# Down-projection tiles loaded ahead, the last block's turns spread, and fewer second-half values from staging

**Profile.** How to read it: one execution, slowest core, us unless ns; L and a number is a source line. 1 busy time by engine, 2 the same in 40 slices (tenths; PEclk the granted TensorE clock), 3 DMA queues, 4 the chain that set the end, 5 groups by cost and what they waited for, 6 DMA issues and landing times.

```text
span 1693.5 us, 34915 instructions; the slowest of 8 cores (1688.5 to 1693.5 us)
## 1 busy us (share of the span) xinstructions
PE 1654.9 (98%) x11373; PEld 851.3 (50%) x11373; DVE 992.6 (59%) x2196; ACT 786.5 (46%) x953; POOL 142.5 (8%) x284
## 2 busy tenths in 40 slices
PE   7999989999999999999999999999999999999998
PEld 4544545445555555555555555555555555554443
DVE  5444475647565756566656656575667466745433
ACT  3336676645445544554445444554445444532111
POOL 2111020012010001000100000000000010001000
PEclk9999999999999999999999999999999999999999
DMA  9799886499916562555346533654274516440521
GB/s 198 174 209 187 172 194 143 121 245 228 249 57 193 171 197 71 172 172 180 95 158 185 175 115 121 205 177 129 88 216 154 174 63 202 156 142 26 184 90 50
DMA packets 158190, 264.04 MB, mean 156 GB/s; under 512 B 14144, under 2 KB 79296, under 8 KB 156992
## 3 DMA queue, kind: packets, MB, share of 16 engines
q1 hardware_dynamic: 140960, 228.25, 44.2%
q0 software_dynamic: 14176, 23.07, 9.9%
q10 hardware_dynamic: 2880, 10.49, 2.1%
HBM read 251.79 MB, written 45.09 MB: 175 GB/s over the span
## 4 chain that ended last, share of the span: by engine, by line
PE 88%; DVE 5%; issue 3%; DMA 3%; ACT 1%; ACTq 0%; POOL 0%; DVEq 0%; SPq 0%; POOLq 0%
PE F L564 20%; PE F L546 18%; PE F L535 18%; PE O L514 12%; PE S L495 7%; PE F L456 4%; PE F L450 4%; PE tp L424 2%; PE O L450 1%; PE O L456 1%; PE O L535 1%; DMA wgu<-gu_bf 1%; DVE bnB L718 1%; DMA wk<-mk 1%; DVE th L866 1%
## 5 line engine op out<-in xcount | busy, mean ns | idle before, releaser
L652 ACT ACTIVATE E<-S 128x2048 bf16<-128x2048 f32 x256 | 480.5, 1877 | 521.0 <-PE S L497 520.3
L546 PE MATMUL F<-x2T,wgu 128*128 128x512 bf16 x1536 | 363.5, 380 | 0.0
L564 PE MATMUL F<-wd_sb,hT 128*128 128x512 bf16 x1536 | 348.8, 379 | 0.0
L535 PE MATMUL F<-x2T,wgu 128*128 128x512 bf16 x1440 | 342.2, 380 | 3.8 <-DMA wgu<-gu_bf 3.8
L514 PEld LDWEIGHTS O<-vt,E 128*128 128x128 bf16 x4096 | 270.5, 98 | 115.8 <-issue 3.2
L514 PE MATMUL O<-vt,E 128*128 128x128 bf16 x4096 | 310.6, 219 | 1.1 <-DVE y L753 1.0
L564 PEld LDWEIGHTS F<-wd_sb,hT 128*128 128x128 bf16 x1536 | 144.5, 98 | 172.4 <-issue 15.7
L535 PEld LDWEIGHTS F<-x2T,wgu 128*128 128x128 bf16 x1440 | 127.7, 98 | 199.4 <-issue 69.1
L546 PEld LDWEIGHTS F<-x2T,wgu 128*128 128x128 bf16 x1536 | 143.5, 98 | 142.1 <-issue 0.8
L764 DVE RECIPROCAL rsx<-accx 128x1 f32<-128x1 f32 x256 | 41.5, 162 | 273.6 <-ACT E L652 273.3
L774 DVE TENSOR_SCALAR vt<-vt,rsx 128x512 bf16<-128x512 bf16 x477 | 166.6, 350 | 49.9 <-DVE rsx L764 44.8
(11 more groups left out here) (99 smaller groups left out, 1215.3 us busy)
## 6 DMA issues: line engine op xcount, KB each, us to landing
wgu<-gu_bf SPq DMA_DIRECT2D x192, 512.0 KB, 4.3
vt<-v_d SPq DMA_DIRECT2D x477, 128.0 KB, 3.5
x<-x SPq DMA_DIRECT2D x32, 512.0 KB, 6.8
out<-x SPq DMA_DIRECT2D x31, 512.0 KB, 4.7
gu_bf<-gu POOLq DMA_DIRECT2D x24, 512.0 KB, 12.9
xl<-x ACTq DMA_DIRECT2D x20, 512.0 KB, 12.4
v_d<-vst SPq DMA_DIRECT2D x8, 1024.0 KB, 10.5
qk<-qk_d SPq DMA_DIRECT2D x14, 512.0 KB, 5.2
```

What stands on the lines that cost most here:

```text
L535: mm = t.matmul(bank[:, :], wgu[i % 4][:, 128 * dt:128 * (dt + 1)], x2T[n % 2][:, 512 * dt:512 * (dt + 1)], start=dt == 0, stop=dt == 7)
L546: mm = t.matmul(F[1][:, :], wgu[i % 4][:, 1024 + 128 * dt:1024 + 128 * (dt + 1)], x2T[n % 2][:, 512 * dt:512 * (dt + 1)], start=dt == 0, s ...
L564: mm = t.matmul(F[half][:, :], hT[:, 512 * ht + 128 * j:512 * ht + 128 * (j + 1)], wd[:, 1024 * ht + 512 * half:1024 * ht + 512 * (half + 1)],
L652: a.activation(to, S[:, :], AF.Exp, scale=0.125, accum_out=accx[:, K % 16:K % 16 + 1]).then_inc(act_exp, 1)
```

**Timings so far.**

| what | value |
|---|---|
| median of 3 runs | 1696.21 us |
| profiled execution, its own time | 1695.1 us |
| span of its slowest core | 1693.5 us (all cores 1688.5 to 1693.5) |
| TensorE matmul busy | 1654.9 us, 98% of the span |
| VectorE busy | 992.6 us, 59% |
| ScalarE busy | 786.5 us, 46% |
| GpSimd busy | 142.5 us, 8% |
| DMA, mean over the span | 156 GB/s; HBM 175 GB/s |

**Reference program.**

```python
def sandwich(x, Mq, Mk, Mv, w_gate, w_up, w_down):      # x: 16 x 2048 x 1024, f32
    # attention: 8 heads, 64 wide for q and k, 128 for v; softmax over the QUERY axis
    z = layernorm(x)
    q, k, v = heads(z @ Mq), heads(z @ Mk), heads(z @ Mv)
    att = softmax(q @ k.T / sqrt(64), axis=1)           # per head: axis of the 2048 rows as the
                                                        # reference reshapes them
    x = x + layernorm(merge(att @ v))                   # att is reshaped (B, C, H, C) before this
    # feed-forward: int32 weights times 1/127, hidden 3072
    z = layernorm(x)
    h = silu(z @ (w_gate / 127).T) * (z @ (w_up / 127).T)
    return x + layernorm(h @ (w_down / 127).T)
```

**Change tried.** The diff does three things. Ten of the 24 down tiles (WD_EARLY) are loaded in the last five steps before the feed-forward, two in each, as soon as TensorE has turned the last tile and finished the last key unit; `wd_sb` is placed where it overlaps the normalization's tiles and the query and key weights, and `hT` moves behind it. The other 14 are loaded one a slot in slots 1 to 14 of the first block. The order of the last 32 units becomes: queries and keys of block 6, values of block 6, queries and keys of block 7, values of block 7; the four tiles of block 7 are turned after units 33, 37, 41 and 45 instead of 33, 35, 37 and 38. DIRECT for the second half of the values falls from 27 to 22, so five more value tiles come from HBM. One turn of tile 7 in the ramp comes one unit later.

```diff
+WD_EARLY = 10
@@ slot_order
-    ahead += halves[0][:6] + [tp(6)] + halves[0][6:] + [tp(7)] + halves[1]
+    ahead += halves[0][:6] + [tp(6)] + halves[0][6:7] + [tp(7)] + halves[0][7:] + halves[1]
...
-    for pair in ((4, 5), (6, 7)):
-        units += [qk(blk, w, i) for blk in pair for w in range(2) for i in range(4)]
-        units += [val(blk, j, c) for blk in pair for j in range(4) for c in range(2)]
-
-    turn_at = {(1, 3, 5, 6)[j] + first: 20 + 4 * b + j for b, first in enumerate((0, 24, 32)) for j in range(4)}
+    for part in ((4, 5), (6,), (7,)):
+        units += [qk(blk, w, i) for blk in part for w in range(2) for i in range(4)]
+        units += [val(blk, j, c) for blk in part for j in range(4) for c in range(2)]
+
+    turn_at = {u: 20 + i for i, u in enumerate((1, 3, 5, 6, 25, 27, 29, 30, 33, 37, 41, 45))}
@@
-DIRECT = (8, 27)
+DIRECT = (8, 22)
@@ build
     wgu = [sb(f"wgu{i}", [128, 2048], BF16) for i in range(4)]
+    wd = sb("wd_sb", [128, NHT * 1024], BF16)
     hT = sb("hT", [128, NHT * 512], BF16)
-    wd = sb("wd_sb", [128, NHT * 1024], BF16)
@@ gpsimd
+            def load_wd(c):
+                g.dma_start(wd[:, 1024 * c:1024 * (c + 1)], wd_hbm[c, :, :]).then_inc(q_wd, 16)
...
                 for p in STEP_SLOTS[K]:
                     after_slot(p)
+                if K >= LEAD - WD_EARLY // 2:
+
+                    g.wait_ge(pe_slot, max(TP_AT[31], qk_slots(7, 1)[-1]) + 1)
+                    for c in range(2):
+                        load_wd(2 * (K - LEAD) + WD_EARLY + c)
...
-                if n == 0 and 1 <= u <= 20:
+                if n == 0 and 1 <= u <= NHT - WD_EARLY:
                     if u == 1:
                         wait_ramp(g)
                     g.wait_ge(pe_gate, u + 1)
-                    for c in range(24 * (u - 1) // 20, 24 * u // 20):
-                        g.dma_start(wd[:, 1024 * c:1024 * (c + 1)], wd_hbm[c, :, :]).then_inc(q_wd, 16)
+                    load_wd(WD_EARLY + u - 1)
```

**Outcome.** The kernel now needs 0.7% more time.

The changed kernel takes 1708.94 us (median of 6 runs), the kernel before 1696.12 us: a ratio of 1.007, interval 1.0055 to 1.0085. That is 12 us slower, outside the predicted range.

What follows compares the result with a forecast made beforehand. TensorE, 98% busy, was taken to bound the kernel, so only its gaps could be won: 1696.2 - 4 + 0.5 = 1692.7 us, 8 times in 10 between 1687.5 and 1698.5 us.

Steps and rivals of the forecast that it cites:

- a gain of 4 us at the turns: Block 7, 240 to 260 us: turning its tiles four units apart wins back idle time and clock loss, about 4 us.
- 0.5 us given back: Where the last turn meets the first turn of the feed-forward's input in one step, about 0.5 us returns.
- nothing from the early tiles: First feed-forward block: the 3.8 us wait at 365 us for a gate-and-up tile was taken as unchanged.
- I take this wait as unchanged.: First feed-forward block, 365 us: the 3.8 us wait for a gate-and-up tile stays, as its load's 18 us shouldn't fall.
- The size of the load: Ten early down tiles, 1.6 us of all DMA engines each, want 16 us ahead of the first feed-forward block.
- the two shares that it read: DMA shares 0.17 and 0.68, from about 312 to 340 us, read as some 12 us of free engine time.
- the 4 us forecast: Start of the first feed-forward block: a backlog of about 4 us of DMA work remains from the early tiles.
- the way to end slower: Early tiles and later key store delay value and gate-and-up loads: 8 us more stalls, 1700 us; slower by over 0.2%: 0.48-free chance 0.18.
- most of the 3.4 us and of the clock loss back: Block 7's turns, 240 to 260 us: idle 2.5 and 0.85 us, clock loss up to 1.7 us; about 4 us back.

**Why the prediction was wrong.**

The prediction was 1692.7 us, a gain of 4 us at the turns, 0.5 us given back, and nothing from the early tiles. Measured were 1707.9 us against 1696.1 us.

**The main cause: ten early tiles don't fit ahead of the first block.** They added 5.4 us to the 126.0 us from first gate to first down matmul when put on the kernel before without the rest of the change, and with them back in their old slots the changed kernel lost 5.7 of its 133.0 us there. With four of them in place of ten the kernel ran level with the one before (ratio 1.0007, 0.9997 to 1.0017), and the stretch was 125.3 us. The landing time of the ramp's last two value stores shows it as a step (325 to 345 us, mean of the 8 cores): 8.4 us before, 8.6 us with none early and the rest of the change, 9.8 us with four, 18.2 us with ten on the old order, 19.4 us in the changed kernel. TensorE's wait for gate-and-up tiles is, in the same order, 3.8, 4.9, 3.0, 7.9 and 9.1 us a core. And its place moves: wherever ten tiles were early, every core waits at the fourth gate group (1.5 to 8.2 us); with none early, no core does, and with four one does.

The Trainium skill says in "DMA: Bandwidth & Descriptors", section "Issuing engines are not separate DMA queues", that transfers started by SyncE, ScalarE and GpSimd run on the same 16 DMA engines and interleave. The traces agree: on the slowest core SyncE's gate-and-up tiles took 16.4 instead of 5.6 us to land beside ten tiles from GpSimd's queue.

**The failed step: "I take this wait as unchanged."** The kernel before waits up to 3.8 us for the seventh gate-and-up tile of the first block; the prediction left that wait as it was and put no other into the sum, though it had found a backlog. The size of the load was right. The prediction had 16 us of engine time for ten tiles and 12 us free (13.0 by the two shares that it read); the trace has 11.6 us by 333 us and 433 of 1440 packets still to go, which took 23.6% of the next 21 us, 5.0 us more. So some 5 us were left over, close to the 4 us forecast. What failed was the price, put at nothing. The prediction asked whether the seventh tile's 18 us from issue to landing would fall; what the backlog struck was the fourth tile. On core 5 that tile landed 11.9 us after its issue before, 1.3 us ahead of its gate matmuls, and 22.1 us after it in the changed kernel. TensorE waited 4.3 to 7.6 us for it on every core, while the wait at the seventh fell to 1.3 us at most. The traffic behind had no room to take the backlog up: the engines were full from 333 us on in the old kernel too (98% busy to 354 us, core 5). Of the queue that carries the store, the values and the gate-and-up tiles, the changed kernel had moved 6.79 MB from 310 to 354 us, where the same order without early tiles had moved 7.68 MB (core 5; 7.21 MB in the kernel before). The waits grew by 5.3 us a core (3.8 to 9.1), and the matmuls after a long wait ran at a lower clock, 3.3 to 3.6 us for eight instead of 1.90 us.

The backlog was priced only as the way to end slower, 8 us of stalls and 1700 us. That was the right mechanism, too small for a time that is set by the slowest core: the stretch came to 133.0 us in the mean but 140.2 us on the core that ended last, and the span grew by 9.1 us in the mean but 12.6 us at the top.

**What the harm isn't.** The late store holds up SyncE's queue, where the next gate-and-up load was issued at 355.8 us, behind a wait that ended at 353.8 us. With that wait and the loads behind it put three slots later the kernel took 1708.7 us, with the same 9.1 us of waits. The 14 tiles that are asked for in the block itself carry a part: with them held back to slots 8 to 21 the stretch still took 130.0 us, so about 3 of 7 us come of what the first slots ask for on top, and the rest is done before.

**The turns: "most of the 3.4 us and of the clock loss back."** The prediction took 4 us from the sum for this, the second step that failed. Nothing came back in sum: the 42 steps took 192.6 us instead of 191.3 us. The prediction took the wait of 2.5 us as work of the turns because they stood beside it. ScalarE's rows say otherwise (start, length, instruction). Before, core 3, and then the changed kernel, core 5:

```profile
239.02 1.88 ACT L652 ACTIVATE E<-S 128x2048 bf16<-128x2048 f32 x1
240.79 0.20 ACT L652 ACTIVATION_READ_ACCUMULATOR E<-S 128x1 f32 x1
240.88 1.52 ACT L660 ACTIVATE y<-y,nbB,rsB 128x512 f32<-128x512 f32 x2
242.29 0.58 ACT L645 CAST qst<-F 128x512 bf16<-128x512 f32 x1
```

```profile
236.39 1.88 ACT L654 ACTIVATE E<-S 128x2048 bf16<-128x2048 f32 x1
238.16 0.20 ACT L654 ACTIVATION_READ_ACCUMULATOR E<-S 128x1 f32 x1
238.25 1.51 ACT L662 ACTIVATE y<-y,nbB,rsB 128x512 f32<-128x512 f32 x2
239.66 0.58 ACT L647 CAST qst<-F 128x512 bf16<-128x512 f32 x1
```

TensorE waits until 243.11 us and 240.48 us for that copy, 99.7 and 99.8 us after its first score matmul, and ahead of the copy in ScalarE's order stand the exponential and the 1.5 us of the attention's layernorm, in both kernels. The turn at this step is the one after unit 33, which the change leaves where it was. The spread turns did win about 0.8 us at 250 to 260 us (idle 0.08 instead of 0.85 us): two waits for VectorE's copy of the attention's output are gone. They lost more at 260 to 280 us. A wait of 0.78 us for VectorE's copy of a value unit is new, and the last turn now shares a step with the first turn of the feed-forward's input. In such a step the copies of units go to ScalarE, and here this copy stands behind a normalization:

```profile
276.66 0.61 PE L426 MATMUL tp<-ident,x 128*128 128x128 bf16 x8
...
276.96 1.23 ACT L629 ACTIVATE xn<-xl,nbA,rsA 128x1024 bf16<-128x1024 f32 x1
...
278.09 0.57 ACT L647 CAST vst<-F 128x512 bf16<-128x512 f32 x1
278.92 0.61 PE L426 MATMUL tp<-ident,xn 128*128 128x128 bf16 x8 [1.65 <-ACT vst L647]
```

The prediction had put 0.5 us on this; the waits of turns for ScalarE's copies went from 0.6 to 2.3 us. This part is read from the traces; no run moved the layernorm or this turn.

**The rest of the 12 us.** The whole change without early tiles was still slower by a ratio of 1.003 (1.0013 to 1.0048), the early tiles alone by 1.003 (1.0018 to 1.0042), so in the time of the slowest core they weigh alike. In the mean core they do not. Over all runs on the chip that ran both, the mean span of the eight cores was 1692.2 us before, 1695.2 us with the change without early tiles (3.0 us more) and 1697.9 us with the early tiles alone (5.7 us more). The slowest core stood 4.2 us above that mean before, 6.8 us above it without early tiles and 3.8 us with the early tiles alone. In the traces the change without early tiles has 193.0 us in the steps instead of 191.3 us, of which the new order makes some 1.3 us, +0.7 us behind the first down matmul (in every kernel with the new order, in none with the old) and one core with an exceptional 10.9 us of waits in the first block. Whether the new order makes such a core likelier, or that was chance, stays open, as does the origin of the 0.7 us; the order, the turns and the smaller share of values from staging were not taken apart.

**What to carry to other kernels.**

Before loads are moved into a gap, lay their engine time against the free engine time up to the next thing that must land, and if it doesn't fit, put the excess into the sum as delay of that thing, unless the traffic behind has slack of its own: here 16.6 us of loads in some 12 us of room raised a wait of 3.8 us a core to 7.9 us by themselves, and 6.8 us of loads raised nothing (3.0 us a core). The loads to look at are all that must land behind the gap, not the one that was waited for before: here the wait moved from the seventh tile to the fourth. A wait is better put down to an instruction's place in its engine's order, not to the new work that lies nearby: list what that engine ran just before the copy that was waited for. Where the slowest of eight cores is the metric, a cost that varies from core to core counts by its worst core.

**What the runs showed of the hardware.**

Behind the longest waits for a tile TensorE ran at its lower level of 1.2 GHz. On the slowest core of the changed kernel TensorE stood still for 5.0 us, and the eight matmuls behind it took 3.50 us at a granted clock of 0.51 (stretch; its length and TensorE's busy time; granted clock third from the end):

```profile
352.60:357.50 4.90, 0.00 (x0) 0.00 (x0) 0.00 (x0) 1.97 (x2) 1.05 (x2) 1.00 0.93 276
357.60:361.00 3.40, 3.40 (x10) 1.23 (x11) 0.78 (x3) 0.00 (x0) 0.00 (x0) 0.51 1.02 272
```

With the 14 later tiles held back, a wait of 2.32 us on one core was followed by eight matmuls in 1.89 us at 1.00, and its wait of 7.51 us by eight in 3.57 us at 0.50. So a long wait cost some 1.7 us on top of its length in the next group alone (3.57 - 1.90). A wait between these lengths went either way: behind one and the same wait of 2.5 us for a query copy in the steps, seven of the eight cores of the kernel before had 3.4 us at 0.50 soon after and the eighth stayed at 1.00; in a second trace of the same kernel it was four and four.
